# Second feed-forward stage begins with three quarters of two output chunks; four weight units folded in the last hidden chunk; last output stored by token half

**Trace summary.** One profiled execution on the slowest core, in us unless ns is written; L12 is line 12 of the kernel. 1 busy time (PEld: TensorE's weight loads), 2 busy tenths in 40 slices (PEclk: granted clock), 3 DMA queues, 4 the chain that ended last, 5 costly groups with the idle time before them and its releaser, 6 DMA issues.

```text
span 2342.3 us, 27795 instructions; the slowest of 8 cores (2338.5 to 2342.3 us)
## 1 busy us (share of the span) xinstructions
PE 2240.7 (96%) x10208; PEld 1000.2 (43%) x10208; DVE 946.5 (40%) x1442; ACT 596.3 (25%) x880; POOL 181.8 (8%) x344
## 2 busy tenths in 40 slices
PE   3899989999999999899999999999999989999999
PEld 1343434444444443334444444444444434444444
DVE  4778863333333225740324112411331275444443
ACT  2463655445444434421111111111111100000000
POOL 1000000000000100011000000000000000000000
PEclk7999989999999999999999999999999989999999
DMA  9633434444444563699544444444444436565652
GB/s 152 174 55 57 70 61 74 73 72 75 78 73 73 92 107 64 99 216 185 93 72 73 75 77 73 73 73 77 76 72 73 76 59 126 118 117 108 116 109 63
DMA packets 64083, 213.71 MB, mean 91 GB/s; under 512 B 7120, under 2 KB 11216, under 8 KB 63952
## 3 DMA queue, kind: packets, MB, share of 16 engines
q0 software_dynamic: 52032, 178.28, 47.2%
q1 hardware_dynamic: 11920, 33.66, 4.0%
HBM read 373.40 MB, written 16.78 MB: 167 GB/s over the span
## 4 chain that ended last, share of the span: by engine, by line
PE 84%; DVE 9%; issue 2%; DMA 2%; ACT 2%; DVEq 0%; SPq 0%; ACTq 0%; POOLq 0%
PE ps L279 62%; PE ps L494 18%; DVE rc L545 2%; DMA wring<-w 2%; PE ps L446 1%; DVE att L548 1%; DVE xcv L548 1%; DVE sc L605 1%; DVE lnx L548 0%; PE ps L303 0%; DMA h_sb<-h 0%; PE ps L296 0%; ACT xcv L806 0%; DVE rc L573 0%; DVE sc L598 0%
## 5 line engine op out<-in xcount | busy, mean ns | idle before, releaser
L279 PE MATMUL ps<-xcv,wring 128*128 128x512 bf16 x4608 | 1015.6, 380 | 13.9 <-DMA wring<-w 7.0
L279 PEld LDWEIGHTS ps<-xcv,wring 128*128 128x128 bf16 x4608 | 450.1, 98 | 561.9 <-issue 23.5
L279 PE MATMUL ps<-lnx,wring 128*128 128x512 bf16 x1536 | 341.8, 381 | 3.6 <-DVE sc L598 3.6
L279 PE MATMUL ps<-att,wring 128*128 128x512 bf16 x1152 | 269.3, 390 | 26.9 <-DVE att L548 25.6
L678 DVE TENSOR_TENSOR rd<-sc,ps 128x1024 bf16<-128x1024 bf16 x54 | 65.9, 1221 | 561.9 <-PE ps L279 561.9
L494 PE MATMUL ps<-x_sb,wring 128*128 128x512 bf16 x1024 | 234.0, 382 | 3.6 <-DVE x_sb L721 3.6
L279 PEld LDWEIGHTS ps<-lnx,wring 128*128 128x128 bf16 x1536 | 150.9, 98 | 186.9 <-issue 7.4
L954 ACT ACTIVATE sc<-ps 128x1024 bf16<-128x1024 f32 x54 | 55.3, 1024 | 662.6 <-PE ps L279 662.6
L997 POOL DMA_DIRECT2D wring<-w x212 | 112.0, 528 | 1276.2 <-PE ps L279 878.7
L279 PEld LDWEIGHTS ps<-att,wring 128*128 128x128 bf16 x1152 | 113.5, 100 | 174.4 <-issue 48.2
L494 PEld LDWEIGHTS ps<-x_sb,wring 128*128 128x128 bf16 x1024 | 100.8, 99 | 126.8 <-issue 7.9
(11 more groups left out here) (151 smaller groups left out, 1728.6 us busy)
## 6 DMA issues: line engine op xcount, KB each, us to landing
wring<-w POOLq DMA_DIRECT2D x212, 512.0 KB, 5.2
wring<-wk POOLq DMA_DIRECT2D x30, 512.0 KB, 5.5
wring<-wv POOLq DMA_DIRECT2D x30, 512.0 KB, 5.4
x_sb<-x SPq DMA_DIRECT2D x2, 4096.0 KB, 37.8
wring<-wq POOLq DMA_DIRECT2D x16, 512.0 KB, 5.1
wring<-wg POOLq DMA_DIRECT2D x16, 512.0 KB, 5.2
wring<-wo POOLq DMA_DIRECT2D x16, 512.0 KB, 7.0
res<-x_sb SPq DMA_DIRECT2D x8, 1024.0 KB, 42.7
```

What stands on the lines that cost most here:

```text
L279: mm = E.matmul(bank(bk), wv[:, c * 128:(c + 1) * 128], rhs(c), start=(c == 0), stop=(c == NCH - 1), skip_group_check=True)
```

**Timings so far.**

| what | value |
|---|---|
| time, median of 3 runs | 2445.98 us (2343.43 to 2723.25) |
| the profiled execution's own time | 2343.87 us |
| its span, slowest core | 2342.3 us |
| TensorE matmul busy | 2240.7 us, 96% |
| VectorE busy | 946.5 us, 40% |
| chain that ended last | TensorE 84%, VectorE 9%, issue 2%, DMA 2%, ScalarE 2% |
| mean granted TensorE clock, slowest core | 0.984 |

**Reference program.**

```python
x = x + _L0_attn_ref(_layernorm(x, axis=-1), ...)      # not touched

def _L0_ffn_ref(x, W1, W2, W3):                        # D = 2048, H = 8192
    up_gate = jnp.einsum('bsd,hd->bsh', x, W1)
    up_lin = jnp.einsum('bsd,hd->bsh', x, W3)
    hidden = jax.nn.silu(up_gate) * up_lin
    hidden = fwht(hidden)
    out = jnp.einsum('bsh,dh->bsd', hidden, W2)
    return out
x = x + _L0_ffn_ref(_layernorm(x, axis=-1), W1, W2, W3)
```

**Modification.** Units 4 to 7 of W2 go into four parts of `xcv` once the first stage's last matmul has read it, instead of into the ring. Four units instead of two are folded behind the product of hidden chunk 62, units 4 to 7 between the last five butterflies. TensorE does groups 0 to 2 of output chunk 0, then groups 0 to 2 of chunk 1, then the last group of both, in the order of the last four butterflies. The residual of a chunk is added four folds later. The last output chunk runs one half of the tokens after the other, with an addition and a store for each.

```diff
         for j in range(64):
-            L2[j] = ring_load(d_w2[j // 4][:, (j % 4) * 2048:(j % 4 + 1) * 2048], "w2p", j + 1)
+            src = d_w2[j // 4][:, (j % 4) * 2048:(j % 4 + 1) * 2048]
+            L2[j] = add_load("e", j - 4, src, ("w2p", j + 1)) if 4 <= j < 8 else ring_load(src, "w2p", j + 1)
...
-            for g in range(4):
+            E.wait_ge(S["bfv"], 31 - 4)
+            for g in range(3):
                 for u in range(4):
-                    if g == 0:
-                        E.wait_ge(S["w2t"], u + 1)
-                    if u == 0:
-                        E.wait_ge(S["bfv"], 32 if g == 3 else 31 - 4)
-                    mm = down(0, g, u, g == 0 and u == 0, g == 3 and u == 3)
-                    if g == 3:
-                        mm.then_inc(S["w2p"], 1)
-            for d in range(1, NCH):
-                if d >= 2:
-                    E.wait_ge(S["xadd"], d - 1)
+                    E.wait_ge(S["w2t"], u + 1)
+                    for i in range(4):
+                        for s in range(2):
+                            down(0, s, 16 * g + 4 * u + i, g + u + i == 0, False)
+            E.wait_ge(S["fpr"], NOP)
+            E.wait_ge(S["fsi"], NOP)
+            for u in range(4):
+                E.wait_ge(S["w2t"], 4 + u + 1)
+                for g in range(3):
+                    for i in range(4):
+                        for s in range(2):
+                            down(1, s, 16 * g + 4 * u + i, g + u + i == 0, False)
+            for d in range(2):
+                for b in range(4):
+                    E.wait_ge(S["bfv"], 28 + b + 1)
+                    for u in range(4):
+                        for s in range(2):
+                            mm = down(d, s, 48 + 4 * u + b, False, b == 3 and u == 3)
+                        if b == 3:
+                            mm.then_inc(S["w2p"], 1)
+            for d in range(2, NCH - 1):
+                E.wait_ge(S["xadd"], d - 1)
                 for u in range(4):
...
+            d = NCH - 1
+            E.wait_ge(S["xadd"], d - 1)
+            for s in range(2):
+                for u in range(4):
+                    E.wait_ge(S["w2t"], 4 * d + u + 1)
+                    for g in range(4):
+                        for i in range(4):
+                            mm = down(d, s, 16 * g + 4 * u + i, g + u + i == 0, g + u + i == 9)
+                mm.then_inc(S["w2p"], 1)
...
                 if f == FCH - 2:
-                    fold(0)
-                    fold(1)
-            E.wait_ge(S["w2t"], 2)
+                    for j in range(4):
+                        fold(j)
+            E.wait_ge(S["w2t"], 4)
             E.wait_ge(S["fhc"], NOP)
             butterfly(bf_a(15))
             E.wait_ge(S["bfv"], nbf)
-            fold(2)
-            fold(3)
-            E.wait_ge(S["w2t"], 4)
+            fold(4)
+            fold(5)
             for b in range(4):
+                E.wait_ge(S["w2t"], 6 + min(b, 2))
                 butterfly(bf_b(3, b))
+                if b < 2:
+                    E.wait_ge(S["bfv"], nbf)
+                    fold(6 + b)
             E.wait_ge(S["bfv"], nbf)
-            for j in range(4, 64):
+            for j in range(8, 64):
                 fold(j)
-                if j % 4 == 1 and j > 4:
-                    residual(E, j // 4 - 1)
-            residual(E, 15)
+                if j % 4 == 1:
+                    residual(E, j // 4 - 2)
+            residual(E, 14)
+            E.wait_ge(S["xr1"], 16 * 8)
+            for s in range(2):
+                E.wait_ge(S["w2p"], 61 + s)
+                E.tensor_tensor(half(xrow[1], s), half(xrow[1], s), bank(s), ALU.add).then_inc(S["xadd"], 1)
...
                     E.wait_ge(S["mg"], 2 * NCH)
+                if ld is L2[4]:
+                    E.wait_ge(S["fl"], groups_upto(NOP))
                 load(ld)
...
-            for d in range(NCH):
+            for d in range(NCH - 1):
                 E.wait_ge(S["xadd"], d + 1)
...
+            for s in range(2):
+                E.wait_ge(S["xadd"], NCH + s)
+                E.dma_start(out=half(d_out[NCH - 1], s), in_=half(xrow[1], s)).then_inc(S["out1"], 16)
```

More of the change, by code:

```diff
@@ L488, in tensor, with down @@
             hadamard(NOP - 1)
[L490 to L498, removed]
+            def down(d, s, c, first, last):
+                g, u, i = c // 16, c // 4 % 4, c % 4
+                return E.matmul(bank((4 if d % 2 == 0 else 0) + s),
+                                wbuf(L2[4 * d + u])[:, g * 512 + i * 128: g * 512 + (i + 1) * 128],
+                                half(hid(c), s), start=first, stop=last, skip_group_check=True)
@@ L516, in tensor @@
                     for g in range(4):
-                        mm = down(d, g, u, g == 0 and u == 0, g == 3 and u == 3)
+                        for i in range(4):
+                            for s in range(2):
+                                mm = down(d, s, 16 * g + 4 * u + i, g + u + i == 0, g + u + i == 9)
                     mm.then_inc(S["w2p"], 1)
+            d = NCH - 1
[4 more added lines that the diff above has]
+                    for g in range(4):
+                        for i in range(4):
+                            mm = down(d, s, 16 * g + 4 * u + i, g + u + i == 0, g + u + i == 9)
+                mm.then_inc(S["w2p"], 1)
         def vector(E):
@@ L1035, in sync @@
                     E.dma_start(out=xrow[d % 2][:, :], in_=d_res[d + 2]).then_inc(S[f"xr{d % 2}"], 16)
+            for s in range(2):
+                E.wait_ge(S["xadd"], NCH + s)
+                E.dma_start(out=half(d_out[NCH - 1], s), in_=half(xrow[1], s)).then_inc(S["out1"], 16)
             E.wait_ge(S["out0"], 16 * 8)
-            E.wait_ge(S["out1"], 16 * 8)
+            E.wait_ge(S["out1"], 16 * 9)
         with nc.allow_low_precision(reason="bf16 activation stores of fp32 accumulations; tolerances validated"), \
```

**Forecast.** TensorE was taken to bound the kernel from its first W2 matmul on, apart from two waits. Waits and slow matmuls (15.1 us) plus 0.6 and 0.4 at the end, 16 us off 2343.87, gave 2328 us, between 2319 and 2340.

**After the run.** The kernel now needs 0.7% less time.

| | before | after |
|---|---|---|
| time, median of 5 runs | 2343.77 us (2343.22 to 2723.25) | 2327.76 us (2326.80 to 2437.81) |
| ratio, 95% interval | | 0.993 [0.9913, 0.9947] |
| the profiled execution's own time | 2343.87 us | 2326.80 us |
| its span, slowest core | 2342.3 us (core 3) | 2325.3 us (core 4) |

What follows compares the result with a forecast made beforehand.

Steps and rivals of the forecast that it cites:

- The two waits: TensorE at the start of the second stage: waits of 6.23 us for a fold and 3.60 us for the last butterfly vanish.
- The slow matmuls: Behind TensorE's two waits, at granted clock 0.50: 16 matmuls took 6.37 us instead of 3.5, 11 took 4.85 instead of 2.4.
- 15.1 us were forecast: Start of the second stage on TensorE: 6.2 + 3.6 + 2.9 + 2.4 us for both waits and the slow matmuls behind them.
- The prediction's 0.221: TensorE's pace at full clock: 32 matmuls take 7.07 us, 0.221 us each.
- The spare time of 2.5 us: Before chunk 0's last quarter: last butterfly ends at 1919.8 us, TensorE asks for it at 1922.3, so 2.5 us to spare.
- The end: Last output chunk by token half: 0.6 us less for the last addition and 0.4 us less for its store.
- Slower, by weight units that land late: Four units in the freed input tile land late; TensorE waits twice, longer than 9.8 us, with two clock drops: some 2355 us.

**Why the prediction was right.**

Main cause: VectorE, with its folds of W2 and last butterflies, had let TensorE wait twice at the start of the second feed-forward stage, 6.23 and 3.60 us on the slowest core, and TensorE ran the matmuls behind each wait at a lower clock. With the change both waits and both slow stretches are gone: from the first W2 matmul to the last addition (the W2 stretch) a core takes 442.3 us instead of 457.4 (medians of eight cores), 15.1 less, and the end is 1.15 us shorter. Together that is 16.2 us of a measured 16.1 (2343.43 to 2327.36 us).

- **The two waits, predicted at 9.8 us: confirmed.** TensorE's list of waits in the second stage is empty after the change. Neither part does it alone. With folds 2 and 3 put back into the changed kernel a wait of 6.26 us returned and the kernel took 2337.5 us; with four early folds alone in the kernel before, the first wait went but the second grew to 6.6, and it took 2338.1 (the kernel before took 2344.3 beside both). The early folds free the start of chunk 0; the three quarters of chunk 1 give TensorE work until the last butterflies are there.
- **The slow matmuls, predicted at 2.9 and 2.4 us: the mechanism right, one term mis-sized.** The prediction took the second stretch from 11 matmuls that took 4.85 us, which were cut off by the edge of the window; all 32 took 9.80 instead of 6.90 on that core, so 2.9. With the two waits filled by unused matmuls the clock stayed at 1.00 and the stretches ran at full pace, though VectorE worked as before: it is TensorE's idling that costs the clock.
- **How the terms add up.** The slow stretch behind the first wait and the second wait are not independent: together they are 6.5 us on every one of the eight cores of the kernel before (2.9 + 3.6 on core 3, 1.6 + 4.9 on core 4), because the last butterfly ends when it ends. Only the slow stretch behind the second wait, 1.6 to 2.9 us, sets the cores apart. So with the waits filled the W2 stretch fell by only 1.5 us: had TensorE come earlier, it would have waited longer. As a sum over what TensorE lost on core 3, 6.2 + 3.6 + 2.9 + 2.9 holds; as a list of what one can save one by one, it does not.
- **That 15.1 us were forecast and 15.1 measured is partly luck.** The forecast was read on core 3, whose W2 stretch was 16.0 us above that of the changed kernel (458.25 to 442.29), while 15.1 is the median of the eight cores. The term cut short by 0.5 us and some 0.3 us that the sum leaves out (a wait is counted from the end of the last matmul, 0.16 us after the next could have started) just make up for it.
- **The pace.** Where the granted clock was 0.50, 1.2 GHz, the trace before shows weight loads, one for each matmul, 0.42 to 0.43 us apart; at a granted clock of 1.00, 2.4 GHz, 32 matmuls take 6.90 us from block to block, 0.216 each. The Trainium skill, TensorE: Matmul & The Clock Gate, section "Wait — 56ns, not 53.3ns?", states 426.7 and 215.7 ns between starts for a matmul of this size (512 columns); the trace agrees. The prediction's 0.221 (7.07 us for 32) and the 0.229 of the section on the kernel before are too high for the pace at full clock: both count a block to the end of its last matmul, and the second counts a slow stretch as well.
- **The spare time of 2.5 us: right in outcome, wrong in both terms.** The prediction let the last butterfly end at 1919.8 us and TensorE ask for it at 1922.3. On the slowest core it ended at 1921.7, mainly because four weight units issued together took a median of 13.4 us to land and VectorE waited 1.62 us for one. With 0.216 instead of 0.221 us a matmul TensorE reached the last quarter already at 1921.4, but it needs the last butterfly only for the last 8 of the 32 matmuls, at 1926.6 (1921.37 + 24 x 0.216). So the spare was 4.9 us, and it is the order of the quarter by butterflies, which the prediction did not count, that gave it: by these times a quarter that waits for all four at once would have waited 0.3 us (an estimate; no run shows it).
- **The end, predicted at 1.0 us: 1.15 measured.** With the new end alone in the kernel before, the trace shows 0.5 us from an addition of half the size and about 0.6 from the store; the whole time could not be told from the kernel before (ratio 1.0004 [0.9977, 1.0031]).
- **Slower, by weight units that land late and make TensorE wait twice, some 2355 us: it did not happen.** One unit came late on four of the eight cores, and the spare time took it.

These lines of the kernel before are the weight loads behind the first wait (start, us), then on core 3 the whole block behind the second wait and the start of the next block, then on core 4 the blocks behind both waits, each with the block that follows:

```profile
1890.52 0.15 PEld L494 LDWEIGHTS ps<-att,wring 128*128 128x128 bf16 x1 [0.28 <-issue]
1890.95 0.15 PEld L494 LDWEIGHTS ps<-att,wring 128*128 128x128 bf16 x1 [0.28 <-issue]
1891.37 0.15 PEld L494 LDWEIGHTS ps<-att,wring 128*128 128x128 bf16 x1 [0.27 <-issue]
...
1913.65 9.96 PE L494 MATMUL ps<-x_sb,wring 128*128 128x512 bf16 x32 [3.60 <-DVE x_sb L721]
1923.45 1.89 PE L494 MATMUL ps<-att,wring 128*128 128x512 bf16 x8
...
1889.61 5.24 PE L494 MATMUL ps<-att,wring 128*128 128x512 bf16 x16 [6.26 <-DVE wring L721]
1894.69 7.07 PE L494 MATMUL ps<-lnx,wring 128*128 128x512 bf16 x31
...
1913.54 8.67 PE L494 MATMUL ps<-x_sb,wring 128*128 128x512 bf16 x32 [4.88 <-DVE x_sb L721]
1922.05 1.89 PE L494 MATMUL ps<-att,wring 128*128 128x512 bf16 x8
```

**What to carry to other kernels.**

Where a busy engine waits a few microseconds at a stage boundary, ask which sequence on the other engine it waits for, and move work of that sequence into that engine's own idle time ahead of the boundary and other ready work into the gap: each alone took 6.5 to 6.6 us off the W2 stretch here, both together 15.1. Two waits on one sequence are not two separate prices, since what is saved at the first, or in the slow matmuls behind it, is waited for at the second until the sequence itself ends earlier or TensorE has something else to do. Count a TensorE wait with the slow matmuls behind it, read over the whole block and not to the edge of a window.

**What the runs showed of the hardware.**

After nearly the same first wait (6.23 to 6.26 us) the granted clock came back at different times on the cores of one execution of the kernel before: the 16 matmuls behind it took 5.08 us on core 4 (mean granted clock 0.67), 5.60 on core 0 (0.61) and 6.37 on core 3 (0.53), against 3.45 at full clock. The 32 behind the second wait took 8.51, 8.59 and 9.80 us on the same cores (0.81, 0.80 and 0.70), against 6.90. The first spread is taken up by the second wait; the second one, 1.3 us, is what made the second stage of the cores differ by up to 1.3 us. Without the waits the stage took 442.29 us on all eight.

In the kernel before, three weight loads of 512 KB around the start of the second stage, issued about 7 us apart, landed 5.1 us (median) after issue. In the changed kernel four issued together there, with a residual load and two more weight loads right behind them, had a median of 13.4 us; between 1885 and 1895 us the DMA engines were busy at 0.99 to 1.05 and moved 166 to 191 GB/s.
